# One deep transformer kernel: another order of work at the tail of its four narrow attentions

**Profiler page.** The page is one execution under the profiler, slowest core; times in us unless marked ns, Lnnn a source line. Parts: engine busy times, 40 slices in busy tenths (PEclk is TensorE's granted clock), DMA queues, the critical chain, the costliest instruction groups (busy, mean ns, idle before and its releaser), DMA issues. The chain is left out here.

```text
span 532.0 us, 8491 instructions
## 1 busy us (share of the span) xinstructions
PE 446.1 (84%) x3141; PEld 289.2 (54%) x3145; DVE 333.0 (63%) x912; ACT 184.8 (35%) x399; POOL 128.4 (24%) x124
## 2 busy tenths in 40 slices
PE   7899859978999777984959889979998999850995
PEld 5455534546778534442535555555665555440994
DVE  4635749993988634464685757577667543761562
ACT  3473000006654021433217467402223463321342
POOL 6200110012245156736130110031002000234144
PEclk8999979989999979995779999999998999985798
DMA  4898000024000003013290000000000400003311
GB/s 158 336 416 367 2 1 0 1 74 125 0 1 1 1 31 90 21 51 86 54 436 4 2 0 2 2 1 0 1 1 0 160 1 1 2 8 127 101 36 35
DMA packets 13960, 36.39 MB, mean 68 GB/s; under 512 B 1072, under 2 KB 11312, under 8 KB 13024
## 3 DMA queue, kind: packets, MB, share of 16 engines
q1 hardware_dynamic: 12544, 32.77, 16.5%
q0 software_dynamic: 1376, 3.09, 1.8%
HBM read 29.08 MB, written 6.77 MB: 67 GB/s over the span
## 5 line engine op out<-in xcount | busy, mean ns | idle before, releaser
L878 POOL TENSOR_TENSOR small<-small,consts 128x4 f32<-128x4 f32 (+2 forms) x15 | 14.9, 990 | 172.1 <-DVE small L850 131.4
L1053 DVE RECIPROCAL work<-ps 128x256 f32<-128x256 f32 x16 | 28.1, 1756 | 43.3 <-PE ps L996 43.3
L136 PE MATMUL ps<-idle 128*128 128x256 bf16 x265 | 47.4, 327 | 5.6 <-DVE x L565 4.5
L1046 DVE TENSOR_REDUCE tops<-ps 128x16 f32<-128x1024 f32 (+1 forms) x32 | 38.9, 1224 | 14.2 <-PE ps L960 13.6
L1098 ACT ACTIVATE work<-ps 128x1024 f32<-128x1024 f32 x32 | 32.1, 1023 | 27.4 <-PE ps L982 27.3
L136 PEld LDWEIGHTS ps<-idle 128*128 128x128 bf16 x265 | 31.0, 120 | 14.5 <-DVE x L565 7.2
L1553 DVE SCALAR_TENSOR_TENSOR x<-ps,work,x 128x128 f32<-128x128 f32 x128 | 33.8, 342 | 6.7 <-PE ps L1529 6.5
L1529 PE MATMUL ps<-wmoe,xnT 128*128 128x512 f32 x64 | 31.1, 642 | 1.4 <-PEq L1488 1.4
L2309 DVE TENSOR_TENSOR work<-ps,work 128x512 f32<-128x512 f32 x22 | 15.2, 691 | 21.7 <-ACT work L2300 21.7
L2300 ACT ACTIVATE work<-ps 128x512 f32<-128x512 f32 x22 | 13.1, 597 | 40.7 <-PE ps L2278 40.7
L1090 ACT ACTIVATE wmoe<-ps 32x128 f32<-32x128 f32 x64 | 17.2, 268 | 24.2 <-PE ps L969 23.6
(11 more groups left out here) (366 smaller groups left out, 1012.2 us busy)
## 6 DMA issues: line engine op xcount, KB each, us to landing
wmoe<-moe_in SPq DMA_DIRECT2D x1, 10752.0 KB, 36.8
wmoe<-moe_in SPq DMA_DIRECT2D x1, 4128.0 KB, 17.8
l1a<-l1a_in SPq DMA_DIRECT2D x1, 2113.5 KB, 11.4
last_in<-wmoe SPq DMA_DIRECT2D x1, 2064.0 KB, 8.2
wmoe<-l2f_in SPq DMA_DIRECT2D x1, 1945.0 KB, 7.7
wmoe<-moe_in SPq DMA_DIRECT2D x1, 1536.0 KB, 7.1
wmoe<-l0f_in SPq DMA_DIRECT2D x1, 1232.0 KB, 5.2
windows_in<-zero SPq DMA_DIRECT2D x1, 1024.0 KB, 9.6
```

The source lines that it names most:

```text
L136: pe.matmul(k.ps[:, bank, col:col + 256], k.idle[:, 0:P], k.idle[:, 0:256], start=True, stop=True)
L1046: dve.tensor_reduce(tops[:, t, :, 0:a.per], k.ps[:, 2 * (t % 2):2 * (t % 2) + 2, :].rearrange("p n (g m s) -> p (n g) m s", g=2, m=a.per), ...
L1053: dve.reciprocal(a.inv[:, b % 2, :], k.ps[:, 5, 0:S]).then_inc(inverted.handle, 1)
```

**Old kernel.**

| What | Value |
|---|---|
| median of three runs | 536.71 us |
| profiled execution, its own time | 533.88 us |
| its span | 532.0 us |
| mean granted TensorE clock | 0.923 |
| TensorE busy | 446.1 us (84%) |
| VectorE busy | 333.0 us (63%) |
| ScalarE busy | 184.8 us (35%) |
| GpSimd busy | 128.4 us (24%) |
| granted clock in 38.6 to 60.9, 335 to 357 and 441 to 468.7 us | 1.00 |
| one projection, 4 TensorE matmuls | 0.71 us |
| one half of the scores by key, 8 TensorE matmuls without the mask | 1.13 us |
| power on GpSimd, 2 tiles, 4 tiles (layer 0) | 0.72 us, 1.04 us |

**Task.**

```python
scores = einsum('bqhd,bkhd->bhqk', q, k) * scale (+ mask)
attn = softmax(scores)                         # exp, sums over keys, division
x = x + (einsum('bhqk,bkhd->bqhd', attn, v) @ W_o + b_o)
xn = (x - mean(x)) * rsqrt(var(x) + eps)       # or x * rsqrt(mean(x*x) + eps); feeds the next block
```

**Patch.**

- Projection b-2 is placed between the two halves of the scores of batch row b. Before, it came behind `weigh(b-1)`. The last two projections come at the end, behind the last `weigh`.
- The probability sums of the last batch row go to bank 0 of PSUM and no longer wait for the inversion of the row before.
- VectorE makes additions 0 and 1 directly behind their own quotients, none behind quotient 2, and additions 2 and 3 behind quotient 3.
- GpSimd normalises tiles 0 to 3, directly behind its first power, under a signal of its own. Before, VectorE did it between additions 2 and 3. The wide attention keeps the old way (`ahead=False`).

```diff
--- before.py
+++ after.py
@@ -809,9 +809,10 @@
 
     GROUPS = ((0, 4), (4, 6), (6, 8))
 
-    def __init__(self, k, src, eps, other=None, other_eps=None, gain=None, load=None):
-        self.load = load
+    def __init__(self, k, src, eps, other=None, other_eps=None, gain=None, load=None, ahead=True):
+        self.load, self.ahead = load, ahead
         self.k, self.src, self.eps, self.other, self.other_eps, self.gain = k, k.tiles(src), eps, other, other_eps, gain
+        self.first = k.sig("first_normed")
         (self.stats, self.aggr, self.square, self.var, self.rstd, self.normed, self.turned, self.centred) = (k.sig(n) for n in (
             "tile_stats", "tile_aggr", "tile_square", "tile_var", "tile_rstd", "tile_normed", "tile_turned", "tile_centred"))
         self.st = k.small[:, 0:48].rearrange("p (t s) -> p t s", s=6)
@@ -822,7 +823,7 @@
         self.nm = k.small[:, 112:120]
         self.dst = k.tiles(k.xn)
         self.base = {g: g.done for g in (self.stats, self.aggr, self.square, self.var, self.rstd, self.normed,
-                                         self.turned, self.centred)}
+                                         self.turned, self.centred, self.first)}
 
     def wait(self, eng, sig, n):
         eng.wait_ge(sig.handle, self.base[sig] + n)
@@ -850,15 +851,16 @@
         dve.tensor_scalar(self.ve[:, 0, a:b], var, self.eps[0], self.eps[1], ALU.mult,
                           ALU.add).then_inc(self.var.handle, 1)
 
-    def normalise(self, dve, g):
-        self.wait(dve, self.rstd, g + 1)
+    def normalise(self, eng, g):
+        done = self.first if self.ahead and g == 0 else self.normed
+        self.wait(eng, self.rstd, g + 1)
         for t in range(*self.GROUPS[g]):
             if self.eps[0] is None:
-                dve.tensor_scalar(self.dst[:, t, :], self.src[:, t, :], self.rs[:, 0, t:t + 1], None,
-                                  ALU.mult).then_inc(self.normed.handle, 1)
+                eng.tensor_scalar(self.dst[:, t, :], self.src[:, t, :], self.rs[:, 0, t:t + 1], None,
+                                  ALU.mult).then_inc(done.handle, 1)
             else:
-                dve.tensor_scalar(self.dst[:, t, :], self.src[:, t, :], self.mv[:, t, 0:1], self.rs[:, 0, t:t + 1],
-                                  ALU.subtract, ALU.mult).then_inc(self.normed.handle, 1)
+                eng.tensor_scalar(self.dst[:, t, :], self.src[:, t, :], self.mv[:, t, 0:1], self.rs[:, 0, t:t + 1],
+                                  ALU.subtract, ALU.mult).then_inc(done.handle, 1)
 
     def keep_last(self, dve):
         k = self.k
@@ -876,11 +878,18 @@
             self.wait(pool, self.var, g + 1)
             half = self.k.c["neghalf"][:, None, 0:b - a].to_broadcast([P, self.n, b - a])
             pool.tensor_tensor(self.rs[:, :, a:b], self.ve[:, :, a:b], half, ALU.pow).then_inc(self.rstd.handle, 1)
+            if self.ahead and g == 0:
+                self.normalise(pool, 0)
 
     def tensor(self, pe):
         k = self.k
         for t in range(TILES):
-            self.wait(pe, self.normed, t + 1)
+            if not self.ahead:
+                self.wait(pe, self.normed, t + 1)
+            elif t < 4:
+                self.wait(pe, self.first, t + 1)
+            else:
+                self.wait(pe, self.normed, t - 3)
             bank, at = (t // 4, t % 4) if t < 6 else (2, t - 6)
             pe.transpose(k.ps[:, bank, at * P:(at + 1) * P], self.dst[:, t, :], k.c["ident"]).then_inc(self.turned.handle, 1)
             if t in (3, 5):
@@ -915,7 +924,8 @@
 
     def count(self):
         for sig, n in ((self.stats, TILES), (self.aggr, TILES), (self.square, 0 if self.eps[0] is not None else 3),
-                       (self.var, 3), (self.rstd, 3), (self.normed, TILES), (self.turned, TILES),
+                       (self.var, 3), (self.rstd, 3), (self.normed, TILES - 4 if self.ahead else TILES),
+                       (self.first, 4 if self.ahead else 0), (self.turned, TILES),
                        (self.centred, 0 if self.other is None else TILES)):
             sig.done += n
 
@@ -939,6 +949,9 @@
 
     def wait(eng, sig, n):
         eng.wait_ge(sig.handle, base[sig] + n)
+
+    def sums(b):
+        return k.ps[:, 5 if b < B - 1 else 0, 0:S]
 
     with k.nc.Block() as block:
         if load:
@@ -989,11 +1002,11 @@
                 wait(pe, expd, 2 * b + 2)
                 if b == 0:
                     wait(pe, tkept, 6)
-                else:
+                elif b < B - 1:
                     wait(pe, inverted, b)
                 for i in range(2):
                     for g, quad in enumerate(QUADS):
-                        ins = pe.matmul(k.ps[quad, 5, 0:S], a.ones(i), a.prob(b, g, i), start=i == 0, stop=i == 1)
+                        ins = pe.matmul(sums(b)[quad], a.ones(i), a.prob(b, g, i), start=i == 0, stop=i == 1)
                 ins.then_inc(summed.handle, 1)
                 if b:
                     wait(pe, normed, b)
@@ -1023,15 +1036,16 @@
             scores_by_key(0, 0)
             turn_tops(TILES - 1)
             scores_by_key(0, 1)
-            for b in range(1, B + 2):
-                if b < B:
-                    wait(pe, tkept, 2 * b + 2)
-                    scores_by_key(b, 0)
-                    scores_by_key(b, 1)
-                if b < B + 1:
-                    weigh(b - 1)
+            for b in range(1, B):
+                wait(pe, tkept, 2 * b + 2)
+                scores_by_key(b, 0)
                 if b >= 2:
                     project(b - 2)
+                scores_by_key(b, 1)
+                weigh(b - 1)
+            weigh(B - 1)
+            project(B - 2)
+            project(B - 1)
             if after:
                 keep_busy(k, pe, 6, bank=3)
                 after.tensor(pe)
@@ -1047,28 +1061,29 @@
                                   k.ps[:, 2 * (t % 2):2 * (t % 2) + 2, :].rearrange("p n (g m s) -> p (n g) m s", g=2,
                                                                                     m=a.per), X,
                                   ALU.max).then_inc(topped.handle, 1)
+            def add(b):
+                wait(dve, out_made, b + 1)
+                if b == 0 and row is not None:
+                    wait(dve, based, 1)
+                x = d3[:, 2 * b:2 * b + 2, :]
+                dve.tensor_tensor(x, k.ps[:, 6 + b % 2, 0:S].rearrange("p (t d) -> p t d", d=D), x,
+                                  ALU.add).then_inc(added.handle, 1)
+                if after:
+                    wait(dve, added, b + 1)
+                    after.tile_stats(dve, 2 * b)
+                    if b:
+                        after.deviate(dve, b - 1)
+
             for b in range(B + 1):
                 if b < B:
                     wait(dve, summed, b + 1)
-                    dve.reciprocal(a.inv[:, b % 2, :], k.ps[:, 5, 0:S]).then_inc(inverted.handle, 1)
+                    dve.reciprocal(a.inv[:, b % 2, :], sums(b)).then_inc(inverted.handle, 1)
                     wait(dve, inverted, b + 1)
                     wait(dve, weighed, b + 1)
                     dve.tensor_tensor(a.oT[:, b % 2, :], a.inv[:, b % 2, :], k.ps[:, 4, 0:S],
                                       ALU.mult).then_inc(normed.handle, 1)
-                if b >= 1:
-                    wait(dve, out_made, b)
-                    if b == 1 and row is not None:
-                        wait(dve, based, 1)
-                    x = d3[:, 2 * b - 2:2 * b, :]
-                    dve.tensor_tensor(x, k.ps[:, 6 + (b - 1) % 2, 0:S].rearrange("p (t d) -> p t d", d=D), x,
-                                      ALU.add).then_inc(added.handle, 1)
-                    if after:
-                        wait(dve, added, b)
-                        after.tile_stats(dve, 2 * b - 2)
-                        if b >= 2:
-                            after.deviate(dve, b - 2)
-                        if b == 3:
-                            after.normalise(dve, 0)
+                if b != B - 2:
+                    add(b - 1 if b >= B - 1 else b)
             if after:
                 after.normalise(dve, 1)
                 after.normalise(dve, 2)
@@ -2387,7 +2402,7 @@
             landed(k, "zeros")(sp)
 
         a = Wide(k)
-        fold = FoldWide(k, a, AttendWide(k, a, 64 ** -0.5, c["a1bo"], k.x, TurnAfter(k, k.x, LN)))
+        fold = FoldWide(k, a, AttendWide(k, a, 64 ** -0.5, c["a1bo"], k.x, TurnAfter(k, k.x, LN, ahead=False)))
         norm_turn(k, [(k.xn, LN_LN)], 0, c["a1g"], c["a1b"], load_experts, fold)
         a = Windows(k)
         xs = k.small[:, 1024:2048]
```

**Forecast.** VectorE's serial chain after the last weighing was taken to bound each narrow attention. Two times 1.45 plus 0.65 plus 0.5 is 4.05 us, off 536.71 us, hence 532.6 us, range 529.6 to 536.2.

**Outcome.** The kernel now needs 1.1% less time.

In twelve interleaved runs each the changed kernel takes 530.09 us in the median (527.65 to 532.61) and the kernel before 535.18 us (533.46 to 539.63). The ratio of the means is 0.9887, with a 95% interval of 0.9859 to 0.9914: 1.1% faster. The time lies inside the predicted range (529.6 to 536.2), near its lower end; the likeliest case, a change within 1%, did not come about.

What follows compares the result with a forecast made beforehand.

Steps and rivals of the forecast that it cites:

- the likeliest case: Whole kernel: time changes by less than 1% either way, chance 0.68, with 532.6 us as the likeliest time.
- start value of 536.71 us: Whole kernel before the change: the time from which the forecast saving of 4.05 us was taken.
- what bounds the tail: Narrow attentions after the last weighing: VectorE's serial chain sets the pace, so what it loses comes off the span.
- an earlier fourth reciprocal: Masked attention: last sums are ready at the handover, so it starts at 53.25 and not 53.81, 0.55 us won.
- the normalising taken off VectorE: Masked attention, ahead of the last addition: VectorE drops 1.11 us of normalising, against a small new wait.
- The case against a gain: GpSimd's four normalisations delay each attention's third reciprocal by 1.5 us, giving 538.6 us; held unlikely.
- about 0.3 us per tile: GpSimd's normalising of four tiles: cost about 0.3 us per tile or more, going by 2.33 us for eight.
- 1.45 us each: Two masked attentions: the last addition moves from 58.23 to about 56.8, saving 1.45 us in each.
- The third reciprocal was late: Masked attention: one more projection ahead of the third weighing delays the third reciprocal by about 0.65 us.
- its full 0.42: Masked attention: the third quotient takes 0.42 us before VectorE hands over to the fourth reciprocal at 53.25.
- 0.65 and 0.5 us: Second and third attention, without a mask: estimated savings left after the stalls, 0.65 and 0.5 us.
- The stall of the moved projections: Unmasked attentions: TensorE waits about 0.5 us for the quotient at each of two projections, giving back 1.0 us.

**Why the prediction was right and wrong.**

**Result.** 1.1% faster (ratio 0.9887, interval 0.9859 to 0.9914), medians 535.18 and 530.09 us. The forecast was 532.6 us, 0.75% or 4.05 us less than a start value of 536.71 us, with "within 1%" as the likeliest case. Of the 2.5 us between forecast and measurement 1.5 come from that start value, a median of three runs; twelve gave 535.18.

**Main cause.** In each narrow attention the tail is VectorE's serial chain of reciprocals, quotients, additions, statistics and normalisations, and the change shortens it. The four attentions, from the first reciprocal to the first TensorE work behind them, sum to 88.30 us before and 84.00 us after (83.99 in a second trace). That is 4.3 us of a difference in means of 6.0 us in the timed comparison.

**Right: what bounds the tail. Not seen: that the parts of the change need each other.** The prediction added an earlier fourth reciprocal (0.55 us) and the normalising taken off VectorE (1.11 us) as if each held alone. Everything changed except the normalisation, which VectorE kept, gave 0.46 us in the attentions. GpSimd's normalisation alone, in the old order, gave 1.73 us. Together they give 4.30 us. The reason is GpSimd's own queue: its four tiles take 3.1 us and its first power, the -1/2 power of the variances, up to 1.64 us. The times that follow are of the fourth attention. In the old order the next power queues behind them, and VectorE waits 1.00 us for it. With the first two additions made early, GpSimd begins at 453.79 us and is through at 456.91, before the next variance at 459.16.

**Right: GpSimd does not hold VectorE up.** The case against a gain was 538.6 us, with each attention's third reciprocal delayed 1.5 us by GpSimd. Beside GpSimd's 3.14 us of normalising the reciprocal took 1.76 us and the quotient 0.42 us, as before. The Trainium skill says in "SBUF — State Buffer", section "Who interferes with whom", that a VectorE instruction with at most one SBUF input and outside the modes that use the second port does not contend with GpSimd; these two read PSUM and at most one SBUF operand, and the trace agrees. GpSimd's own cost was sized too low, at about 0.3 us per tile "or more" from a row of another operation; it is 0.79 us (3.14 us for four). That cost nothing, because in every attention GpSimd is through at least 1.4 us before its next request.

**Terms within the attentions that were mis-sized.** For the masked ones 1.45 us each was forecast, and 1.75 and 1.89 came out. The third reciprocal was late by 0.54 us instead of 0.65. The fourth starts 0.34 us after the quotient's start (51.85 to 52.19) and not after its full 0.42. In the fourth attention three small variance instructions also left the path ahead of the fourth reciprocal. For the unmasked ones 0.65 and 0.5 us was forecast and 0.41 and 0.25 came out. The stall of the moved projections was foreseen (0.41 us twice, forecast 0.5), but cutting the 16 products of scores in two also costs TensorE some 0.3 us each time: the third reciprocal came 1.99 us late, not 1.65. That the sum of 4.05 us came so near the 4.30 measured is in part luck: 0.74 us too little in the masked attentions and 0.49 us too much in the others cancel.

**Wrong: that the attentions are all of the difference.** The prediction summed only the four attentions (two times 1.45, 0.65 and 0.5 us) and so put the time outside them, and TensorE's clock there, at no difference. That step failed. The means differ by 6.0 us in the timed comparison, and by 6.4 us over all 62 and 18 runs with a recorded clock. The 1.7 to 2.1 us beyond the attentions go along with TensorE's granted clock, whose mean is 0.917 for the kernel before and 0.924 for the changed one. Between executions of equal clock (0.920 to 0.923; 31 and 8 of them) the difference is 4.6 us. A third of the runs before (21 of 62) had 0.914 or less and averaged 539.3 us, the rest 535.0; none of the 18 changed runs was that low. Taking those 21 away leaves 5.0 us of difference, so the low runs are worth 1.4 us and some 0.7 us remain beyond the attentions.

**What stays open.** The change's share in this clock effect is not settled. The two partial versions (all but GpSimd's normalising, and that alone) had it as well: their ten runs each had mean clocks of 0.924 and 0.922 and lay 2.3 and 2.4 us lower than their attentions explain. It is not tied to one place: behind the fourth attention the clock was at 1.2 GHz in one trace of the changed kernel and at 2.4 GHz in the other. Nor is it tied to the tails: an execution of the kernel before at 0.913 had a span 4.1 us longer than one at 0.923, and 3.0 of these lay between the first and the second attention, in shared code. That TensorE's idle time in the tails matters is shown in one direction only. Taking 14 idle products out of each tail of the changed kernel lowered the mean clock to 0.902 and cost 8.7 us (538.75 us). Adding 16 to each tail of the kernel before left the mean where it was (ratio 0.9991, interval 0.9961 to 1.0021; clock 0.915), though none of its twelve runs took over 537.5 us, where 23 of 62 without them did. That the change keeps the clock up by having less idle time in its tails is therefore not shown.

**What to carry to other kernels.**

Before an engine off the critical path is given a serial piece, look at what is already in its queue. Here the offload was worth 1.7 us alone and 0.5 us was the reordering's own, while both together gave 4.3 us, because only then did the offloaded piece end before the next short request to that engine. Price each part alone and then together, and do not just add. Moving work into a gap between two TensorE groups is free only if its input is ready by then: with the mask it was, without it TensorE waited 0.41 us each time. When a forecast rests on one timeline, leave room for the clock: runs of one unchanged kernel differed by more than 6 us here (533.5 to 540.2), and stretches of the same code ran at either of TensorE's two levels, 1.2 and 2.4 GHz. A start value from three of them was 1.5 us off that from twelve.

**What the runs showed of the hardware.**

- Fourteen idle bf16 products in each of four tails, which take 0.82, 0.60 and 0.60 us by the rows, decided over 8.7 us: 530.0 with them against 538.75 us without, with mean clocks of 0.924 and 0.902. In the second tail without them the clock fell to 1.2 GHz after a stretch with TensorE busy for 1.97 of 4 us; the longest single wait in that tail was 1.92 us.
- The same instructions got either clock. At 11 to 13 us one execution was granted 0.50 and another 1.00, and the end of the fourth attention of the kernel before ran at 1.00 in one trace and at 0.50 in the other. The Trainium skill says in "TensorE: Matmul & The Clock Gate", "Part 1: The HAM clock gate", that the gate's observation runs freely and does not restart with the kernel. By that rule such a difference needs no cause in the program, and the traces agree: the kernel before, unchanged, showed both levels in the same tail.
- GpSimd needs 3.14 us for four tiles of 128x128 with two scalar operands, VectorE 1.11 us; with one scalar operand 2.35 and 0.87 us.
- Some small VectorE instructions with SBUF operands were stretched beside GpSimd's normalising: of six in the fourth attention, with the GpSimd part alone, one from 0.17 to 0.22 us and two from 0.16 to 0.30 and 0.23 us, while three kept their time. One of the rows:

```profile
463.51 0.30 DVE L850 TENSOR_SCALAR small<-small 128x2 f32<-128x2 f32 x1
```
